# Edge-feature matmuls of a graph attention layer as interleaved pairs of chunks on two row tiles

## Chip, cores and metric

The kernel runs on one core of a Trainium2 chip. The metric is the device time of one execution in microseconds (us); the time before is the median of three runs. TensorE has a granted clock with two levels in the trace, 1.0 (2.4 GHz) and 0.5 (1.2 GHz); a figure between them is a mean over a stretch. Below, a stretch at the upper level is called warm, one at the lower level cold.

## What is computed

One graph attention layer over 12,500 nodes and 400,000 edges that are sorted by destination; all data are fp32. Cut to what matters here:

```python
h = relu(layernorm(x))                                  # [12500, 128]
x_proj = concat([h[src], efeats], 1) @ W_proj.T + b     # [400000, 128], 4 heads of 32
e = sum(x_proj * attn_vec, -1)                          # [400000, 4]
ex = exp(e - segment_max(e, dst)[dst])
alpha = ex / segment_sum(ex, dst)[dst]
h_neigh = segment_sum(x_proj * alpha, dst)              # [12500, 128]
out = x + layernorm(relu((h_neigh + h) @ W_out.T + b_out)) * gamma + beta
```

`efeats` has 64 features per edge, so the part of `x_proj` that comes from the edges is a matmul that contracts over only 64 rows.

## The kernel before

A first stage projects all nodes once into a table of rows of 132 numbers (128 projected features and 4 attention logits) in DRAM. The main loop then takes the edges in 125 periods `s` of 25 tiles of 128 edges. The tiles of a period form 9 chunks: eight of three tiles (`CT = 3`) and a last one of a single tile.

Per period and chunk `c` the engines do this, and each engine runs an order written out by hand:

- GpSimd (POOL, `gathers`, L403) gathers 128 table rows per tile into the buffer `G[q]`, one of two. Before the gathers of a chunk it waits until the sums of that chunk, two periods back, have read the buffer.
- SyncE (SP, `loads`) brings the period's edge features `ef` (64 partitions, 3,200 edges, 800 KB) with one DMA (L309), and small index arrays.
- TensorE (PE) multiplies the edge features by `we` (`edge_part`, L491), a tile at a time as 64 x 128 by 64 x 132, into one of two PSUM banks, `e_ps[0]` or `e_ps[1]`.
- VectorE (DVE) adds that bank to the gathered rows (`add_chunk`, L711). Later it weights the rows by the attention (`weight`, L841), and adds the sums to the accumulator `U` (`accumulate`, L861).
- TensorE sums the weighted rows per destination (`sums`, L539), two matmuls of 128 x 128 by 128 x 133 per tile, into three PSUM banks in turn. A fp32 matmul stands in the trace as two entries, so a full chunk of sums has 12 entries and a full chunk of edge matmuls has 6.
- ScalarE (ACT) builds the selection matrices for the sums (L1039, L1045).

The loop is pipelined by hand: `period(s)` runs over nine steps `c` = 0 to 8. In step `c` the sums, the weights and the accumulation belong to older periods (chunk `c + 3` of `s - 2` for `c` < 6, chunk `c - 6` of `s - 1` from step 6 on), the add belongs to chunk `c` of `s`, and the attention of `s - 1` is worked off in steps 0 to 5. In a step TensorE takes: the sums, then the edge matmuls of the *next* chunk `c + 1` (in step 8 those of chunk 0 of the next period), then the piece of attention, if there is one. The edge matmuls of chunk `c + 1` wait for the add of chunk `c - 1` only, as there are two banks. In a step DVE takes: the accumulation of tile 0, the weights for the next step, the accumulation of tile 1, the add of chunk `c`, the accumulation of tile 2, with pieces of attention in between. The sums of a tile wait until the accumulation three tiles back has freed their bank.

Pieces of attention in TensorE's order: transposes in steps 0 (L501), 1 (L506), 2 (L512) and 4 (L517, L522), and in step 5 a small matmul (L525) that waits for DVE's last operation of that step. After step 5 DVE loads 25 offsets into registers (in `offsets`) before it rescales (L827 to L834).

Of the kernel before, what the change touches and what calls it, by code (L numbers as in the profile page):

```python
# [22 lines left out]
P = 128  # L23
# [8 lines left out]
SE = TILES * P  # L32
CT = 3
CHUNKS = -(-TILES // CT)
LAG = 6
BIG = 1.0e30
EPS = 1e-5
# [13 lines left out]
def gnn_layer(nc, x, meta, seg, dq, ef, w_nat, w_t, b_proj, attn, wo_t, b_out, gamma, beta, out):  # L51
# [12 lines left out]
    with ExitStack() as ctx:  # L64
# [17 lines left out]
        UC = max((BLK + 1) * UW, NC * TW)  # L82
        U = sb("U", [P, UC])
        h = sb("h", [P, NC * D])
        WK = max(2 * TILES * UW + 2 * SE, 4 * SE + 1, NC * D)
        work = sb("work", [P, WK])
        G = [work[:, q * TILES * UW:(q + 1) * TILES * UW].rearrange("p (t w) -> p t w", w=UW) for q in range(2)]
        ef_sb = [work[0:ED, 2 * TILES * UW + q * SE:2 * TILES * UW + (q + 1) * SE] for q in range(2)]
        ncrel_all = sb("ncrel_all", [P, TILES, NS])
        boff = [sb(f"boff{q}", [1, TILES], I32) for q in range(2)]  # L90
        meta_sb = [sb(f"meta{q}", [P, 3 * TILES], I32) for q in range(2)]
# [30 lines left out]
        tri = sb("tri", [P, P])  # L122
        iota = sb("iota", [P, 2 * P])
        wx = sb("wx", [P, TW])
        we = sb("we", [ED, TW])
        wnat = sb("wnat", [P, D + ED])
        ablk = sb("ablk", [P, HEADS])
        bcol = sb("bcol", [P, 1])
# [123 lines left out]
        x_piece = [max(i for i in range(len(x_cuts) - 1) if x_cuts[i] <= g * GRP) for g in range(NG)]  # L252
        s_x = [sem(f"s_x{i}") for i in range(len(x_cuts) - 1)]
        t_cuts = sorted(set(range(0, NG, 5)) | {NG - 1, NG})
        WLOADS = 9

        dq_v = work[:, 0:SE + 1].bitcast(I32)
        st_v = work[:, SE + 1:2 * SE + 1]
# [28 lines left out]
        @block.sync  # L287
        def _(sp):
            for i in range(len(x_cuts) - 1):
                if x_cuts[i + 1] == NC:  # L290
                    sp.wait_ge(s_h0, 1)
                load_nodes(sp, h, x_cuts[i], x_cuts[i + 1], s_x[i])
                if i == 1:
                    sp.wait_ge(s_w, 16 * WLOADS)
                    sp.dma_start(dq_v[0:NS, :], dq).then_inc(s_dq, 16)

            def loads(s, q):

                peel = isinstance(s, int)
                if not peel or s >= 2:  # L300
                    sp.wait_ge(s_add, (s - 1) * CHUNKS)
                    settle(sp)
                    sp.wait_ge(s_id, (s - 1) * 2)
                settle(sp)
                sp.dma_start(meta_sb[q][:], meta[bass.ds(s, 1)].rearrange("o p m -> (o p) m")).then_inc(s_meta[q], 16)
                if not peel or s >= 2:
                    sp.wait_ge(s_e, (s - 1) * CHUNKS)
                settle(sp)
                sp.dma_start(ef_sb[q], ef[bass.ds(s, 1)].rearrange("o d e -> (o d) e")).then_inc(s_ef[q], 16)  # L309
                if not peel or s >= 2:  # L310
                    sp.wait_ge(s_acc, (s - 1) * TILES)
                if peel and s == 0:
                    sp.wait_ge(s_boff, 16)
                settle(sp)
                sp.dma_start(boff[q][:], boff_dram[bass.ds(s, 1), :]).then_inc(s_off[q], 16)
                if not peel or s >= 2:
                    sp.wait_ge(s_r, (s - 1) * 5)
                    settle(sp)
                    sp.wait_ge(s_cut, (s - 1) * 4)
                settle(sp)  # L320
                sp.dma_start(seg_sb[q][:], seg[bass.ds(s, 1)].rearrange("o r e -> (o r) e")).then_inc(s_seg_in[q], 16)


            sp.wait_ge(s_seg, 6)
            sp.dma_start(boff_dram, boffs[0:NS, :]).then_inc(s_boff, 16)

            for g0, g1 in zip(t_cuts, t_cuts[1:]):
                sp.wait_ge(s_tab, g1)
                c0, c1 = g0 * GRP, min(g1 * GRP, NC)
                sp.dma_start(cols_of(table, c0, c1), cols_in(U, c0, c1, TW)).then_inc(s_tout, 16)  # L330

            sp.wait_ge(s_segt, 1 + NBT)
            loads(0, 0)
            loads(1, 1)

            sp.wait_ge(s_u0, 1)
            sp.dma_start(cols_of(neigh, 0, NC), cols_in(U, 0, NC)).then_inc(s_z, 16)
            with nc.Fori(0, TURNS, engines=(sp.engine,), hint_back_edge=True) as k:
                for j in range(UNROLL):
                    loads(k * UNROLL + 2 + j, j % 2)  # L340
            for s in LEFT:
                loads(s, s % 2)

            sp.wait_ge(s_agg, NT)
            sp.wait_ge(s_add, NS * CHUNKS)
            load_nodes(sp, work, 0, FULL, s_xd)
            if NC > FULL:
                sp.wait_ge(s_w0, 1)
                load_nodes(sp, work, FULL, NC, s_xd)
            STORE_LAG = 6  # L350
            for g in range(NG + STORE_LAG):
                if g < NG:


                    if g * GRP < BLK:
                        sp.wait_ge(s_sca[g % 4], 16 * scattered(g))
                    if g >= 4:
                        sp.wait_ge(s_yT, g - 3)
                    c0, k = group(g)
                    sp.dma_start(cols_in(U, c0, c0 + k), cols_of(neigh, c0, c0 + k)).then_inc(s_zin[g % 4], 16)  # L360
                if g >= STORE_LAG:
                    j = g - STORE_LAG
                    c0, k = group(j)
                    sp.wait_ge(s_res, 3 * (j + 1))
                    full = min(k, FULL - c0)
                    if full > 0:
                        sp.dma_start(cols_of(out, c0, c0 + full), cols_in(res[j % 3], 0, full)).then_inc(s_out[j % 3], 16)
                    if full < k:
                        sp.dma_start(out[FULL * P:N, :],
                                     res[j % 3][0:N - FULL * P, full * D:k * D]).then_inc(s_out[j % 3], 16)  # L370
            for i in range(3):
                sp.wait_ge(s_out[i], 16 * sum(count_nodes(group(j)[0], sum(group(j))) for j in range(i, NG, 3)))
# [53 lines left out]
        def _(pe):  # L426
# [2 lines left out]

            pe.matmul(ps[7][:, 0:HEADS], wnat[:, 0:D], ablk[:], start=True, stop=True)  # L430
            pe.matmul(ps[7][0:ED, 4:4 + HEADS], wnat[:, D:D + ED], ablk[:], start=True, stop=True)
            pe.wait_ge(s_wc, 2)
            pe.matmul(ps[7][:, 8:8 + HEADS], bwide[:], ablk[:], start=True, stop=True).then_inc(s_aw, 1)

# [44 lines left out]
            pe.wait_ge(s_segc, NBT)  # L479
            pe.wait_ge(s_tab, NG)  # L480

            def edge_part(s, q, turn, c):

                peel = isinstance(s, int)
                if c == 0:
                    pe.wait_ge(s_ef[q], (turn + 1) * 16)
                if not peel or s * CHUNKS + c >= 2:
                    pe.wait_ge(s_add, s * CHUNKS + c - 1)
                bank = e_ps[(q * CHUNKS + c) % 2]
                for i, t in enumerate(chunk_tiles(c)):  # L490
                    mm = pe.matmul(bank[:, i * TW:(i + 1) * TW], ef_sb[q][:, t * P:(t + 1) * P], we[:],  # L491
                                   start=True, stop=True)
                mm.then_inc(s_e, 1)

            def attention(u, step):
# [50 lines left out]
            def period(s, q, turn, new=True, att=True, old=True, cur=True, more=True):  # L546

                for c in range(CHUNKS):
                    if c < LAG and old:
                        pe_slot[0] = q  # L550
                        sums(s - 2, c + CHUNKS - LAG)
                    if c >= LAG and cur:
                        pe_slot[0] = 1 - q
                        sums(s - 1, c - LAG)
                    if new and c + 1 < CHUNKS:
                        edge_part(s, q, turn, c + 1)
                    if more and c + 1 == CHUNKS:
                        edge_part(s + 1, 1 - q, turn + q, 0)
                    if att and c in (0, 1, 2, 4, 5):
                        attention(s - 1, {0: 0, 1: 1, 2: 2, 4: 3, 5: 4}[c])  # L560

            edge_part(0, 0, 0, 0)
            period(0, 0, 0, att=False, old=False, cur=False)
            period(1, 1, 0, old=False)
            with nc.Fori(0, TURNS, engines=(pe.engine,), hint_back_edge=True) as k:
# [32 lines left out]
        def _(dve):  # L598
# [4 lines left out]
            def weight_columns(step):  # L603
# [6 lines left out]
                if step == 1:  # L610
                    dve.wait_ge(s_aw, 1)
                    dve.tensor_copy(wx[:, D:TW], ps[7][:, 0:HEADS]).then_inc(s_wc, 1)
                    dve.tensor_copy(we[:, D:TW], ps[7][0:ED, 4:4 + HEADS]).then_inc(s_wc, 1)
                    dve.tensor_copy(bias[:, D:TW], ps[7][:, 8:8 + HEADS]).then_inc(s_wc, 1)
                    dve.wait_ge(s_wc, 5)

# [88 lines left out]
            def add_chunk(s, q, turn, c):  # L705
# [3 lines left out]
                dve.wait_ge(s_e, s * CHUNKS + c + 1)  # L709
                rows = G[q][:, ts[0]:ts[-1] + 1, 0:TW]  # L710
                dve.tensor_tensor(rows, rows,  # L711
                                  e_ps[(q * CHUNKS + c) % 2][:, 0:len(ts) * TW].rearrange("p (t w) -> p t w", w=TW),
                                  ALU.add).then_inc(s_add, 1)

            def node_ids(s, q):
# [255 lines left out]
        def _(act):  # L971
# [5 lines left out]
            act.dma_start(bcol[:], b_proj.rearrange("a d -> d a")).then_inc(s_w, 16)  # L977
            act.dma_start(wnat[:], w_nat).then_inc(s_w, 16)
            act.dma_start(wx[:, 0:D], w_t[0:D, :]).then_inc(s_w, 16)
            act.dma_start(we[:, 0:D], w_t[D:D + ED, :]).then_inc(s_w, 16)  # L980
            act.dma_start(bias[:, 0:D], b_proj.to_broadcast([P, D])).then_inc(s_w, 16)
            act.dma_start(wo[:], wo_t).then_inc(s_wd, 16)
            act.dma_start(bo[:], b_out).then_inc(s_wd, 16)
# [159 lines left out]
```

## Time and profile before

| | |
|---|---|
| Time, median of 3 runs | 4317.66 us (4316.97 to 4332.02) |
| Profiled execution, span from first to last instruction | 4329.8 us |
| Busy: PE, DVE, POOL, ACT | 3628.9, 3110.1, 3084.7, 2395.0 us |
| Granted TensorE clock, mean | 0.814 |

The profile is of one execution. The span is 12.1 us longer than the median and 2.2 us shorter than the longest of the three runs. A row of the timeline gives the start in us, the length in us, the engine, the line, what is written and read, how many instructions were merged, and in square brackets the idle time before it with its releaser. A row of the waits gives the engine and line, who released it, and then total us, number and longest.

### The profile page before, as it was taken

What the parts mean: (1) busy time and instruction counts of PE and PEld (TensorE: products, weight loads), DVE (VectorE), ACT (ScalarE), POOL (GpSimd) and SP (SyncE); (2) the same over time, 40 slices, a digit from 0 to 9 for tenths busy, and PEclk for the clock granted to TensorE, in tenths of its full rate; (3) what the DMA queues carried; (4) which work ended last, traced back from release to release, by engine and by line L of the source; (5) the groups of instructions that cost most, each with busy time, mean ns of one, the idle gap of its engine ahead of it and who ended that gap; (6) DMA issues with size and microseconds to landing.
All of it is one profiled execution on the core that took longest, in us unless ns stands there. A gap on an engine that the chain in (4) does not pass through costs nothing.

```text
span 4329.8 us, 90216 instructions
## 1 busy us (share of the span) xinstructions
PE 3628.9 (84%) x21236; PEld 3160.5 (73%) x21236; DVE 3110.1 (72%) x9489; ACT 2395.0 (55%) x5081; POOL 3084.7 (71%) x3232
## 2 busy tenths in 40 slices
PE   4688888888888888888888888888888888888868
PEld 3577777777777777777777777777777777777757
DVE  6577777777777777777777777777777777777755
ACT  5355555555555555555555556555555555555534
POOL 0777777777777777777777777777777777777655
PEclk9678878877888888878887888888878788788878
DMA  5533333333333333333333333333333333333244
GB/s 134 150 80 88 77 78 86 78 78 86 77 80 85 79 87 81 83 83 78 88 79 80 87 79 87 79 88 79 82 84 79 85 79 78 87 79 85 68 117 122
DMA packets 204876, 374.56 MB, mean 87 GB/s; under 512 B 74705, under 2 KB 138850, under 8 KB 196495
## 3 DMA queue, kind: packets, MB, share of 16 engines
q0 software_dynamic: 103136, 217.81, 20.9%
q1 hardware_dynamic: 100202, 154.02, 14.9%
q14 instruction: 235, 1.93, 0.2%
q10 hardware_dynamic: 1282, 0.46, 0.1%
q8 instruction: 21, 0.34, 0.0%
HBM read 346.20 MB, written 25.88 MB: 86 GB/s over the span
## 4 chain that ended last, share of the span: by engine, by line
PE 46%; issue 15%; DVE 13%; DMA 10%; POOL 10%; DVEq 3%; ACT 1%; POOLq 0%; SPq 0%; ACTq 0%
PE ps L539 29%; PE ps L491 12%; POOL work L403 9%; DMA work<-table_dram,meta 9%; DVE U L861 5%; DVE ext L764 1%; DVE work L841 1%; DVEq L848 1%; DVE work L711 1%; DVEq L861 1%; DVE suf L750 1%; DVE ccomp L777 1%; DVE carry L773 1%; PE ps L525 1%; POOL neigh_dram L420 1%
## 5 line engine op out<-in xcount | busy, mean ns | idle before, releaser
L403 POOL DMA_INDIRECT work<-table_dram,meta x3125 | 2955.9, 946 | 1088.5 <-issue 917.9
L539 PE MATMUL ps<-work,selmem 128*128 128x133 f32 x12500 | 2188.3, 334 | 197.9 <-DVE U L861 98.4
L539 PEld LDWEIGHTS ps<-work,selmem 128*128 128x128 f32 x12500 | 1930.2, 233 | 337.9 <-DVE U L861 252.6
L861 DVE TENSOR_TENSOR U<-U,ps 128x266 f32 x3125 | 1327.4, 425 | 628.2 <-PE ps L539 536.5
L1045 ACT ACTIVATE selmem<-selmem 128x768 f32<-128x768 f32 x1125 | 895.3, 796 | 1302.0 <-PE ps L539 1275.8
L1039 ACT ACTIVATE selmem<-iota,ncrel 128x256 f32<-128x256 f32 x3125 | 1354.6, 493 | 1.3 <-issue 1.3
L491 PE MATMUL ps<-we,work 64*128 64x132 f32 x6250 | 1197.3, 332 | 38.0 <-DVE work L711 26.5
L491 PEld LDWEIGHTS ps<-we,work 64*128 64x128 f32 x6250 | 952.3, 222 | 224.6 <-issue 103.7
L711 DVE TENSOR_TENSOR work<-work,ps 128x396 f32<-128x396 f32 x1125 | 590.3, 525 | 190.4 <-DMA work<-table_dram,meta 186.1
L841 DVE TENSOR_TENSOR work<-work,ps 128x384 f32<-128x384 f32 x1125 | 576.3, 512 | 0.0
L525 PE MATMUL ps<-r,hot 1*128 1x4 f32 x250 | 60.9, 312 | 165.9 <-DVE r L817 163.1
L525 PEld LDWEIGHTS ps<-r,hot 1*128 1x128 f32 x250 | 50.0, 247 | 192.6 <-DVE r L817 189.1
L512 PE MATMUL ps<-ident,ccomp 1*100 1x1 f32 x250 | 28.6, 181 | 192.2 <-DVE ccomp L777 192.2
L827 DVE TENSOR_SCALAR fac<-ps 128x4 f32<-128x4 f32 x125 | 20.3, 162 | 226.7 <-issue 226.7
L512 PEld LDWEIGHTS ps<-ident,ccomp 1*100 1x100 f32 x250 | 21.6, 125 | 213.1 <-issue 213.1
L420 POOL DMA_INDIRECT neigh_dram<-U,rowi x98 | 122.0, 1245 | 75.4 <-DVE U L937 46.1
L1062 ACT ACTIVATE rr<-dr 1x4 f32<-1x4 f32 x125 | 25.5, 204 | 243.9 <-DVE dr L812 188.4
L1059 ACT ACTIVATE pt<-dd 100x128 f32<-100x128 f32 x125 | 38.7, 310 | 172.5 <-DVE dd L794 172.5
L620 DVE BATCH_NORM_STATS2 stats<-selmem 128x6 f32<-128x128 f32 x98 | 21.4, 281 | 84.0 <-ACT selmem L1096 84.0
L582 PE MATMUL ps<-ident,h 128*128 128x128 f32 x196 | 45.4, 320 | 35.0 <-DMA U<-neigh_dram 35.0
L1053 ACT COPY lc<-work 128x100 f32<-128x100 f32 x125 | 45.8, 366 | 47.6 <-DVE work L711 46.4
L764 DVE COPY ext<-ps 1x400 f32<-1x400 f32 x125 | 69.3, 554 | 0.0
(110 smaller groups left out, 1945.6 us busy)
## 6 DMA issues: line engine op xcount, KB each, us to landing
work<-in_ef SPq DMA_DIRECT2D x125, 800.0 KB
work<-table_dram,meta POOLq DMA_INDIRECT x3125
seg<-in_seg SPq DMA_DIRECT2D x125, 50.8 KB
neigh_dram<-U SPq DMA_DIRECT2D x1, 6272.0 KB, 25.4
U<-neigh_dram SPq DMA_DIRECT2D x24, 256.0 KB, 2.9
out_h<-selmem SPq DMA_DIRECT2D x24, 256.0 KB, 2.3
table_dram<-U SPq DMA_DIRECT2D x4, 1320.0 KB, 6.7
meta<-in_meta SPq DMA_DIRECT2D x125, 37.5 KB
```

What stands on the lines that cost most here:

```text
L403: pool.indirect_dma_start(G[q][:, t, 0:TW], None, table, bass.IndirectOffsetOnAxis(ap=meta_sb[q][:, t:t + 1], axis=0)).then_inc(s_gat[q][c ...
L420: pool.indirect_dma_start(neigh, bass.IndirectOffsetOnAxis(ap=rowi[:, b:b + 1], axis=0), U[:, b * UW:b * UW + D], None, bounds_check=N - 1 ...
L491: mm = pe.matmul(bank[:, i * TW:(i + 1) * TW], ef_sb[q][:, t * P:(t + 1) * P], we[:], start=True, stop=True)
L512: mm = pe.transpose(sm_ps[0:GH, 400 + i:401 + i], ccomp[0:1, i * GH:(i + 1) * GH], ident[0:1, 0:1])
L525: pe.matmul(sm_ps[:, 404:404 + HEADS], hot[0:1, :], r1[0:1, :], start=True, stop=True).then_inc(s_rf, 1)
L539: mm = pe.matmul(agg_ps[t % 3][:, b * UW:(b + 1) * UW], sel[cc % 3][:, t - cc * CT, b * P:(b + 1) * P], G[pe_slot[0]][:, t, :], start=True ...
L711: dve.tensor_tensor(rows, rows, e_ps[(q * CHUNKS + c) % 2][:, 0:len(ts) * TW].rearrange("p (t w) -> p t w", w=TW), ALU.add).then_inc(s_add, 1)
L764: dve.tensor_copy(ext[0:1, :, :, 1:TILES + 1], sm_ps[0:1, 0:4 * GH].rearrange("o (k h t) -> o k h t", k=4, h=HEADS)).then_inc(s_car, 1)
L841: dve.tensor_tensor(rows, rows, w.unsqueeze(3).to_broadcast([P, len(ts), HEADS, HD]), ALU.mult).then_inc(s_f, 1)
L861: dve.tensor_tensor(two, two, agg_ps[t % 3][:, 0:2 * UW], ALU.add).then_inc(s_acc, 1)
L1039: act.activation(dist[par][:, i, :], iota[:], ACT.Abs, bias=ncrel[q][:, t:t + 1]).then_inc(s_dist, 1)
L1045: act.activation(sel[cc % 3][:, 0:len(ts), :], dist[par][:, 0:len(ts), :], ACT.Relu, bias=1.0, scale=-1.0).then_inc(s_sel, 1)
```

## The change

The 64 feature rows of the edges were in partitions 0 to 63. Now the even chunks are in partitions 0 to 63 and the odd chunks in partitions 64 to 127, and `we` is there twice. Chunks are handled in four pairs (`edge_pair`): even chunk on the upper row tile of TensorE into bank 0, odd chunk on the lower row tile into bank 1, tile by tile in turn. The ninth chunk, of one tile, is done alone (`edge_rest`). The pair of chunks 2g and 2g + 1 waits for the adds of all chunks before it. Pairs stand at the end of steps 1, 3 and 5, behind that step's attention, and for the next period's first pair at the end of step 8; the single tile stands at the end of step 7. The edge features come with three DMAs in place of one, in runs of 384 edges (1,536 bytes) per feature.

```diff
-            def edge_part(s, q, turn, c):
-                peel = isinstance(s, int)
-                if c == 0:
-                    pe.wait_ge(s_ef[q], (turn + 1) * 16)
-                if not peel or s * CHUNKS + c >= 2:
-                    pe.wait_ge(s_add, s * CHUNKS + c - 1)
-                bank = e_ps[(q * CHUNKS + c) % 2]
-                for i, t in enumerate(chunk_tiles(c)):
-                    mm = pe.matmul(bank[:, i * TW:(i + 1) * TW], ef_sb[q][:, t * P:(t + 1) * P], we[:],
-                                   start=True, stop=True)
+            def edge_tile(q, c, i):
+                b, g = c % 2, c // 2
+                rows = slice(b * ED, (b + 1) * ED)
+                cols = slice((g * CT + i) * P, (g * CT + i + 1) * P)
+                return pe.matmul(e_ps[b][:, i * TW:(i + 1) * TW], ef_sb[q][rows, cols], we[rows, :], start=True, stop=True)
+
+            def edge_pair(s, q, turn, g):
+                if g == 0:
+                    pe.wait_ge(s_ef[q], (turn + 1) * 48)
+                if not isinstance(s, int) or s * CHUNKS + 2 * g > 0:
+                    pe.wait_ge(s_add, s * CHUNKS + 2 * g)
+                for i in range(CT):
+                    low = edge_tile(q, 2 * g, i)
+                    high = edge_tile(q, 2 * g + 1, i)
+                low.then_inc(s_e, 1)
+                high.then_inc(s_e, 1)
+
+            def edge_rest(s, q):
+                pe.wait_ge(s_add, s * CHUNKS + 2 * PAIRS - 1)
+                for i, t in enumerate(chunk_tiles(2 * PAIRS)):
+                    mm = edge_tile(q, 2 * PAIRS, i)
                 mm.then_inc(s_e, 1)
...
-                    if new and c + 1 < CHUNKS:
-                        edge_part(s, q, turn, c + 1)
-                    if more and c + 1 == CHUNKS:
-                        edge_part(s + 1, 1 - q, turn + q, 0)
                     if att and c in (0, 1, 2, 4, 5):
                         attention(s - 1, {0: 0, 1: 1, 2: 2, 4: 3, 5: 4}[c])
-
-            edge_part(0, 0, 0, 0)
+                    if new and c % 2 and c // 2 + 1 < PAIRS:
+                        edge_pair(s, q, turn, c // 2 + 1)
+                    if new and c == 2 * PAIRS - 1:
+                        edge_rest(s, q)
+                    if more and c + 1 == CHUNKS:
+                        edge_pair(s + 1, 1 - q, turn + q, 0)
+
+            edge_pair(0, 0, 0, 0)
...
-                sp.dma_start(ef_sb[q], ef[bass.ds(s, 1)].rearrange("o d e -> (o d) e")).then_inc(s_ef[q], 16)
+                edges = ef[bass.ds(s, 1)].rearrange("o d e -> (o d) e")
+                paired = edges[:, 0:2 * PAIRS * CT * P].rearrange("d (g b e) -> d g b e", b=2, e=CT * P)
+                for b in range(2):
+                    sp.dma_start(ef_sb[q][b * ED:(b + 1) * ED, 0:PAIRS * CT * P].rearrange("d (g e) -> d g e", e=CT * P),
+                                 paired[:, :, b, :]).then_inc(s_ef[q], 16)
+                sp.dma_start(ef_sb[q][0:ED, PAIRS * CT * P:EW], edges[:, 2 * PAIRS * CT * P:SE]).then_inc(s_ef[q], 16)
```

Outside the loop the change adds one weight load (`we` a second time) and one small matmul in the first stage.

## Rows read from the trace of the kernel before

**Rows 1.** The page: busy time by engine, its share of the span, and instructions.
```profile
PE 3628.9 (84%) x21236; PEld 3160.5 (73%) x21236; DVE 3110.1 (72%) x9489; ACT 2395.0 (55%) x5081; POOL 3084.7 (71%) x3232
```

**Rows 2.** The page's groups: busy us, mean ns of one; idle before, releaser.
```profile
L403 POOL DMA_INDIRECT work<-table_dram,meta x3125 | 2955.9, 946 | 1088.5 <-issue 917.9
...
L491 PE MATMUL ps<-we,work 64*128 64x132 f32 x6250 | 1197.3, 332 | 38.0 <-DVE work L711 26.5
```

**Rows 3.** The waits of the whole span: total us, times, longest.
```profile
POOL work L403 <- issue: 917.9, 2786, 57.3
DVE U L861 <- PE ps L539: 536.5, 685, 2.7
...
DVE work L711 <- DMA work<-table_dram,meta: 186.1, 143, 4.7
...
POOL work L403 <- PE ps L539: 165.4, 322, 3.9
```

**Rows 4.** Timeline of POOL, one gather that waits for nothing.
```profile
2007.37 0.95 POOL L403 DMA_INDIRECT work<-table_dram,meta  x1 [0.30 <-issue]
```

**Rows 5.** Timeline of PE in one period, steps 0, 3, 4 and 5.
```profile
2010.46 1.63 PE L539 MATMUL ps<-work,selmem 128*128 128x133 f32 x12
2012.02 0.94 PE L491 MATMUL ps<-we,work 64*128 64x132 f32 x6
2012.89 0.32 PE L501 MATMUL ps<-ident,lc 128*100 128x128 f32 x1
...
2022.14 1.68 PE L491 MATMUL ps<-we,work 64*128 64x132 f32 x6
2023.75 3.03 PE L539 MATMUL ps<-work,selmem 128*128 128x133 f32 x12
2026.71 1.59 PE L491 MATMUL ps<-we,work 64*128 64x132 f32 x6
...
2031.11 0.38 PE L525 MATMUL ps<-r,hot 1*128 1x4 f32 x2 [1.20 <-DVE r L817]
```

**Rows 6.** Timeline of DVE, same period: adds of steps 8, 1, 3; first accumulations.
```profile
2010.24 0.28 DVE L711 TENSOR_TENSOR work<-work,ps 128x132 f32<-128x132 f32 x1
...
2011.32 0.43 DVE L861 TENSOR_TENSOR U<-U,ps 128x266 f32 x1 [0.36 <-PE ps L539]
...
2013.80 0.43 DVE L861 TENSOR_TENSOR U<-U,ps 128x266 f32 x1 [0.42 <-DVE U L861]
...
2015.57 0.56 DVE L711 TENSOR_TENSOR work<-work,ps 128x396 f32<-128x396 f32 x1
...
2016.68 0.43 DVE L861 TENSOR_TENSOR U<-U,ps 128x266 f32 x1 [0.20 <-PE ps L539]
...
2023.01 0.54 DVE L711 TENSOR_TENSOR work<-work,ps 128x396 f32<-128x396 f32 x1
...
2025.14 0.43 DVE L861 TENSOR_TENSOR U<-U,ps 128x266 f32 x1 [0.53 <-PE ps L539]
...
2029.17 0.43 DVE L861 TENSOR_TENSOR U<-U,ps 128x266 f32 x1 [1.73 <-PE ps L539]
...
2030.90 0.15 DVE L817 TENSOR_SCALAR r<-rr 1x4 f32<-1x4 f32 x1
...
2033.88 0.43 DVE L861 TENSOR_TENSOR U<-U,ps 128x266 f32 x1
```

**Rows 7.** Two stretches of that period: us; PE, PEld, DVE, ACT, POOL busy; clock; DMA.
```profile
2010.40:2020.10 9.70, 8.08 (x63) 7.01 (x61) 8.61 (x23) 6.63 (x15) 7.26 (x9) 1.00 0.21 52
2020.10:2031.10 11.00, 9.73 (x48) 8.56 (x48) 7.49 (x26) 3.83 (x9) 8.27 (x9) 0.69 0.22 56
```

**Rows 8.** DMA queue q1 while edge features load (64) and index arrays load (254).
```profile
q1 hardware_dynamic: 64, 0.82, 93.1%
...
q1 hardware_dynamic: 254, 0.09, 19.2%
```

**Rows 9.** What SP's queue waited for, whole span: total us, times, longest.
```profile
SPq L284 <- DVE U L861: 3519.2, 121, 47.4
```

More of the change, by code:

```diff
@@ L34 @@
 CHUNKS = -(-TILES // CT)
+PAIRS = CHUNKS // 2
+EW = (TILES - PAIRS * CT) * P
 LAG = 6
@@ L84, in gnn_layer @@
         h = sb("h", [P, NC * D])
-        WK = max(2 * TILES * UW + 2 * SE, 4 * SE + 1, NC * D)
+        WK = max(2 * TILES * UW + 2 * EW, 4 * SE + 1, NC * D)
         work = sb("work", [P, WK])
         G = [work[:, q * TILES * UW:(q + 1) * TILES * UW].rearrange("p (t w) -> p t w", w=UW) for q in range(2)]
-        ef_sb = [work[0:ED, 2 * TILES * UW + q * SE:2 * TILES * UW + (q + 1) * SE] for q in range(2)]
+        ef_sb = [work[:, 2 * TILES * UW + q * EW:2 * TILES * UW + (q + 1) * EW] for q in range(2)]
         ncrel_all = sb("ncrel_all", [P, TILES, NS])
@@ L124, in gnn_layer @@
         wx = sb("wx", [P, TW])
-        we = sb("we", [ED, TW])
+        we = sb("we", [2 * ED, TW])
         wnat = sb("wnat", [P, D + ED])
@@ L254, in gnn_layer @@
         t_cuts = sorted(set(range(0, NG, 5)) | {NG - 1, NG})
-        WLOADS = 9
+        WLOADS = 10
         dq_v = work[:, 0:SE + 1].bitcast(I32)
@@ L431, in _ @@
             pe.matmul(ps[7][0:ED, 4:4 + HEADS], wnat[:, D:D + ED], ablk[:], start=True, stop=True)
+            pe.matmul(ps[7][ED:2 * ED, 4:4 + HEADS], wnat[:, D:D + ED], ablk[:], start=True, stop=True)
             pe.wait_ge(s_wc, 2)
@@ L612, in weight_columns @@
                     dve.tensor_copy(wx[:, D:TW], ps[7][:, 0:HEADS]).then_inc(s_wc, 1)
-                    dve.tensor_copy(we[:, D:TW], ps[7][0:ED, 4:4 + HEADS]).then_inc(s_wc, 1)
+                    dve.tensor_copy(we[:, D:TW], ps[7][:, 4:4 + HEADS]).then_inc(s_wc, 1)
                     dve.tensor_copy(bias[:, D:TW], ps[7][:, 8:8 + HEADS]).then_inc(s_wc, 1)
@@ L711, in add_chunk @@
                 dve.tensor_tensor(rows, rows,
-                                  e_ps[(q * CHUNKS + c) % 2][:, 0:len(ts) * TW].rearrange("p (t w) -> p t w", w=TW),
+                                  e_ps[c % 2][:, 0:len(ts) * TW].rearrange("p (t w) -> p t w", w=TW),
                                   ALU.add).then_inc(s_add, 1)
@@ L979, in _ @@
             act.dma_start(wx[:, 0:D], w_t[0:D, :]).then_inc(s_w, 16)
-            act.dma_start(we[:, 0:D], w_t[D:D + ED, :]).then_inc(s_w, 16)
+            act.dma_start(we[0:ED, 0:D], w_t[D:D + ED, :]).then_inc(s_w, 16)
+            act.dma_start(we[ED:2 * ED, 0:D], w_t[D:D + ED, :]).then_inc(s_w, 16)
             act.dma_start(bias[:, 0:D], b_proj.to_broadcast([P, D])).then_inc(s_w, 16)
```

## The prediction

> **What bounds the kernel now.** I read the page first, then its groups, the waits, and last the timeline of one period. The page shows PE busy 84% of the span, DVE 72%, POOL 71% [rows 1]. That looks like a kernel bound by PE, but the groups say otherwise. A gather takes POOL 0.946 us, and POOL's idle time before gathers is 1088.5 us, put down mostly to "issue", which is the engine's own pace [rows 2]. A gather that waits for nothing comes 0.30 us after the one before it [rows 4]. So 25 gathers cost 25 x 1.246 = 31.15 us, whatever else happens. All gathers together, without the first wait of 57.3 us [rows 3], take 2955.9 + 1088.5 - 57.3 = 3987 us, or 31.9 us per period. POOL is thus held up by only 0.75 us per period, 94 us in all: that is the most that any change of PE's work can win while the gathers stay as they are. The wait that does it is POOL's for the sums of PE [rows 3].
>
> The second loop is PE with DVE: sums, accumulation, add, next edge matmuls. In it DVE waits 536.5 us for sums (4.3 per period) and 186.1 us for gathers (1.5 per period) [rows 3]. Without its waits for gathers this loop would take 31.9 - 1.5 = 30.4 us, a little less than POOL's 31.15. Two loops of nearly one length share the time, so lengthening the second by more than 0.75 us shows.
>
> **What the pair removes on PE.** A full chunk of sums has 12 entries in 1.63 us, a full chunk of edges has 6 in 0.94 us: 0.115 us per entry warm; cold 3.03 and 1.59: 0.24 us [rows 5]. From the start of a warm edge chunk to the next operation it is 0.87 us (2012.02 to 2012.89), that is 6 x 0.115 plus 0.18 for the way in and out of it [rows 5]. Cold it is 1.61 us (2022.14 to 2023.75), or 0.17 beside the entries; I use 0.18 for both. Edge matmuls are visited nine times per period now and five times after: 4 x 0.18 = 0.7 us less. There are 6250 edge entries, 50 per period [rows 2].
>
> Whether the two row tiles run side by side, no row shows, as all edge matmuls of before use the same 64 rows. The nearest rows are those entries: a pair costs at best what one chunk costs (6 entries) and at worst what two cost (12). An instruction stream in order, with two entries of the even chunk and then two of the odd one, lets the second of one tile run with the first of the other; the last has no partner. I take 7 entry times, near the lower end: 7 x 0.115 + 0.18 = 0.99 us warm, 1.86 cold. Serial it would be 1.56 and 3.06. Over four pairs that takes 20 entry times off PE, 2.3 us warm and 4.8 cold.
>
> The entries of one tile follow each other at 0.115 us, one after the other [rows 5]. The Trainium skill, page "TensorEngine Tiling (Array Packing)", section "Key Properties", says that different tiles can execute weight loads and matmuls in parallel; by that rule the pair is the short one and the time is my forecast, without it the time is that of the serial rival below. No run so far shows which.
>
> **What the order adds.** Before, edges for chunk c + 1 needed the add of c - 1, a step old; PE waited for adds 26.5 us in the whole span, 0.2 us per period [rows 2]. Now a pair fills both banks, so it needs the add of the very step in which it stands. Behind it in PE's queue are the sums of the next step, and for those DVE waits with its first accumulation, POOL with its gathers, and ACT with its selection buffers. I walk this through the period of rows 5 to 7. From the start of sums to DVE's first accumulation there lie 0.86 us warm (2010.46 to 2011.32) and 1.39 cold (2023.75 to 2025.14) [rows 5, 6]. With 0.06 us from the add's end to PE (as from DVE's end at 2030.90 + 0.15 to PE's start at 2031.11 [rows 5, 6]), a pair puts 0.06 + 0.99 + 0.86 = 1.9 us warm, 0.06 + 1.86 + 1.39 = 3.3 us cold between an add and the next step's first accumulation.
>
> Step 8 to 0, warm: the add ends at 2010.52, the accumulation moves from 2011.32 to 2012.43, 1.1 us late [rows 6]. Step 0 has no edges any more and so PE catches up; DVE's own work from 2011.32 takes 2.06 us (to 2013.80 less its 0.42 of waiting), so the next first accumulation is at 2014.5 instead of 2013.80, 0.7 late. Step 1 to 2: the add, 0.7 late, ends at 2016.83; accumulation at 2018.73 instead of 2016.68, 2.05 late. Step 2 is a chain on DVE that ends in PE's second transposes; it passes the 2.05 on. Step 3 to 4: the add ends at 2023.55 + 2.05 = 2025.6, the accumulation follows 1.9 or 3.3 later, at 2027.5 or 2028.9, so 2.4 late if warm, 3.8 if cold [rows 6]. In step 4 the edges are gone, which DVE had waited for (1.73 us at 2029.17 [rows 6]), so the lateness falls to some 0.4 warm, 2.6 cold. Step 5 to 6: the pair goes between the matmul at 2031.11 and the sums; DVE is meanwhile loading its offsets until the rescale and would accumulate only at 2033.88 [rows 6]. L525 ends at 2031.5. Warm, 2031.5 + 0.99 + 0.86 = 2033.35 is hidden there; cold, 2031.5 + 1.86 + 1.39 = 2034.75 is not, and costs 0.8. This cover is the one that ends if DVE's offsets got shorter, at most 1.9 us warm per period.
>
> So the walk gives +0.4 us warm and +3.4 cold. The clock of steps 3 to 5 was 0.69, about 60% at the lower level, after 1.00 in steps 0 to 2 [rows 7]: 0.4 x 0.4 + 0.6 x 3.4 = +2.2 us. This period is a hard one, since PE made DVE wait only 0.2 to 0.4 us in steps 0 to 2; the mean of 4.3 us per period says that PE is often the later one there, and then the removed entries count at once. The other bound is a loop that is PE's alone: -(2.3 + 0.7) = -3.0 us. Between -3.0 and +3.4 I take +1.6: nearer to the walk, which comes from the real order, with something off for periods in which PE was late. The loop of PE and DVE then takes 30.4 + 1.6 = 32.0 us and passes POOL.
>
> **The feature load.** 64 packets of 12,800 bytes keep the engines 93.1% busy for 3.7 us: 0.86 us each [rows 8], and a gather that falls between them lands late. The same bytes in 512 pieces of 1,536 plus 64 of 512 cost by bytes 0.10 us per piece, with the 0.023 us of a small packet (19.2% of 16 x 1.9 us over 254 [rows 8]) on top 0.13: 3.3 to 4.2 us in all, against 3.4. The first of it is needed at the end of step 8, three steps after the issue, so the load stays hidden; if it did not, each period would lose what the load is late, at most the 0.8 us by which it may grow. A gather now waits behind a small piece only, which takes between nothing and all of the 1.5 us off DVE's gather waits; with a slower loop most of them vanish anyway. I leave 0.3 us. SP issues two more DMAs, and behind them stand its waits for DVE, 3519.2 us in total [rows 9]: no cost. The added weight load and small matmul, once each, lie within a microsecond.
>
> **Sum.** 32.0 + 0.3 = 32.3 us per period against 31.9, +0.35 to 0.4 us x 125 = some +45 us. The profiled execution had a span of 4329.8 us, so 4375 of its like; the median of runs is 12.1 us lower: 4317.66 + 45 = 4362.
>
> **Rivals.** *Faster, POOL's floor.* If PE is the late one in most steps, or the clock stays warm with fewer edges in the cold stretch, the walk's +0.4 is the whole cost, 30.8 us is below POOL, and the finer load removes the disturbances: 31.15 + 0.15 = 31.3 us, -0.6 x 125 = -75: 4243. For it: 4.3 us of waits for sums per period, five visits in place of nine. Against it: most of these waits stand behind chains of DVE and not behind edges.
>
> *Even.* An increase of +1.0 to +1.3 gives 31.7 to 32.0 us: 4296 to 4339.
>
> *Serial, the change doesn't do what it says.* If the two row tiles take turns, a pair takes 12 entry times. The same walk gives 1.3, 3.2, 4.1 warm and 6.0 cold, ending at +2.1 warm and +7 cold at the step to 6; discounted as before, +3.5. The loop takes 33.9 us, with 0.3 for gathers 34.2, +2.3 x 125 = +288: 4605. This decides as soon as a pair costs more than about 9 entry times.
>
> *Two banks at once.* That belongs to the price above and is no case of its own. The trace shows edges for one bank while DVE reads the other, with hardly a wait [rows 2]. The Trainium skill, same page, section "Gotcha 1: PSUM Pressure", says that different row tiles must not use one PSUM bank at the same time; that is why a pair takes both banks and none is left to run ahead. By edges that could still run a step ahead the sum would be the faster rival's.
>
> **Numbers.** Forecast, row tiles overlap and the tight wait costs somewhat more than is won (4340 to 4430): 0.41. Faster: 0.25. Even: 0.14. Serial or nearly (4430 to 4640): 0.20. What a measurement of this kernel can tell from no change is about 0.5%, 22 us. Faster by more than that 0.26, within it 0.17, slower 0.57. The range goes from 4255 (some of the faster case is below) to 4600 (half of the serial case): about 0.8 in it. The likeliest case's own range is 4340 to 4430.
>
> **What the profile after would show.** Pairs overlap: the 12 edge entries of a pair take 0.9 to 1.1 us warm, and PE's busy time falls by 250 to 450 us (20 entry times and four ways in and out, 125 times, less what idles); serial: 1.6 us and hardly any fall. The tight wait: a new wait of the edge matmuls for the add, several tenths at each of four places, 100 us or more in total, and DVE's waits for sums up from 536.5 us. The first accumulations of steps 2 and 4 wait 1.3 us and more, those of steps 1 and 5 nearly nothing. POOL's waits for sums rise from 165.4 us if I am right and fall below 110 us if the faster rival is. DVE's waits for gathers fall from 186.1 us. The feature load shows as about 576 packets. The forecast is wrong if PE warms: its mean clock, 0.814, should stay within 0.76 to 0.84; outside it the walk's weights are off. It is wrong as well if the overlap is none, or if the gathers land late because of the many small packets.

## The result and the profile after

The changed kernel takes 4425.35 us (median of 4 runs, 4416.24 to 4432.64) against 4317.32 us (median of 4) for the kernel before on the same chip. The ratio is 1.0247, 95% interval 1.0226 to 1.0267: slower by 2.5%. The profiled execution has a span of 4424.0 us, 94.2 us more than that of before.

The page of the changed kernel, its busy line and the groups that answer to [rows 1, 2]:

```profile
PE 3052.6 (69%) x21238; PEld 2652.8 (60%) x21238; DVE 3106.4 (70%) x9489; ACT 2399.4 (54%) x5081; POOL 3091.8 (70%) x3232
...
L410 POOL DMA_INDIRECT work<-table_dram,meta x3125 | 2964.1, 949 | 1177.2 <-issue 881.3
...
L495 PE MATMUL ps<-we,work 64*128 64x132 f32 x6250 | 656.0, 342 | 367.8 <-DVE work L734 355.9
```

PE works 576 us less than before (3628.9 to 3052.6), and the edge entries alone are busy 656.0 us in place of 1197.3. The kernel is slower all the same. Edge matmuls, which waited for adds for 26.5 us, now wait for 355.9. Each period takes (2964.1 + 1177.2 - 57.3) / 125 = 32.67 us, against 31.9: 0.77 us x 125 = 96 us, the whole difference of the spans (94.2 us). Nothing outside the loop counts. The medians differ by 108 us, because the profiled execution of before has a span some 12 us above its median and that of the changed kernel does not.

The waits of the changed kernel over the whole span, which answer to [rows 3]:

```profile
POOL work L410 <- issue: 881.3, 2692, 57.3
DVE U L884 <- PE ps L560: 779.9, 717, 2.7
...
PE ps L495 <- DVE work L734: 355.9, 375, 9.4
...
POOL work L410 <- PE ps L560: 287.3, 405, 4.7
...
DVE work L734 <- DMA work<-table_dram,meta: 60.2, 54, 3.6
```

DVE waits for sums 243 us more (536.5 to 779.9), 1.95 us per period, and for gathers 126 us less (186.1 to 60.2), 1.0 per period. POOL, whose waits for sums rise from 165.4 to 287.3, is held up by the slower loop.

The timeline of the changed kernel shows the place. First steps 1 and 2, where the clock is at its upper level (1.00 in the windows further down), then steps 3 and 4, at the lower:

```profile
2015.94 0.56 DVE L734 TENSOR_TENSOR work<-work,ps 128x396 f32<-128x396 f32 x1
...
2016.55 0.94 PE L495 MATMUL ps<-we,work 64*128 64x132 f32 x12 [0.22 <-DVE work L734]
...
2017.43 1.63 PE L560 MATMUL ps<-work,selmem 128*128 128x133 f32 x12
...
2018.28 0.43 DVE L884 TENSOR_TENSOR U<-U,ps 128x266 f32 x1 [1.44 <-PE ps L560]
...
2024.67 0.54 DVE L734 TENSOR_TENSOR work<-work,ps 128x396 f32<-128x396 f32 x1
...
2025.27 1.69 PE L495 MATMUL ps<-we,work 64*128 64x132 f32 x12 [0.94 <-DVE work L734]
...
2026.89 2.59 PE L560 MATMUL ps<-work,selmem 128*128 128x133 f32 x12
...
2028.27 0.43 DVE L884 TENSOR_TENSOR U<-U,ps 128x266 f32 x1 [2.07 <-PE ps L560]
```

Read it from top to bottom. The add ends at 2016.50, the pair starts 0.05 us later, its 12 entries take 0.94 us, exactly what 6 took before [rows 5], the sums start at 2017.43, and DVE accumulates at 2018.28 after 1.44 us of idling. Cold, the same chain takes from 2025.21 to 2028.27, with 2.07 us of idling. So the row tiles overlap in full, and the pair is nevertheless long enough to stop DVE.

The idle time of DVE before the first accumulation of each step, whatever ended it, averaged from the traces over 108 periods of each kernel (us per period; a dash is 0.04 or less):

```
step                      6     7     8     0     1     2     3     4     5
before                 0.05  0.07  0.40  1.18  0.67  0.33  1.03  0.27  0.95
after                  0.56   -    0.20  1.69  0.21  1.44  1.01  1.35  0.29
e2  pairs, one tile    1.51   -    0.20  2.21  0.23  2.39  1.04  2.68  0.62
e4  pairs moved        0.05   -    0.21  0.88  0.23  0.25  0.98   -    0.21
e8  pair 6,7 moved     0.05   -    0.20  1.71  0.22  1.44  0.99  1.20  0.31
e9  pairs 2-5 moved    0.45   -    0.22  1.98  0.26  0.20  1.00   -    0.20
e10 two tight waits    0.05  0.06  0.36  1.02  0.54  1.94  1.08  1.22  1.15
```

Lateness comes in at steps 0, 2, 4 and 6, right behind the four pairs (+0.5, +1.1, +1.1, +0.5), and part of it is given back at steps 1 and 5, where PE has fewer edge entries ahead than before (-0.5, -0.7), and at step 8 (-0.2). Together that is +1.8 us per period.

### The profile page after: what moved, and what is told of

It is laid out like the page before. It is cut to its first block and busy times, and to the rows that moved or that the text cites. A ratio compares the mean times of both kernels' runs of the same rounds, so it can differ in the third digit from the quotient of the medians.

```text
span 4424.0 us, 90831 instructions
## 1 busy us (share of the span) xinstructions
PE 3052.6 (69%) x21238; PEld 2652.8 (60%) x21238; DVE 3106.4 (70%) x9489; ACT 2399.4 (54%) x5081; POOL 3091.8 (70%) x3232
## 5 line engine op out<-in xcount | busy, mean ns | idle before, releaser
L410 POOL DMA_INDIRECT work<-table_dram,meta x3125 | 2964.1, 949 | 1177.2 <-issue 881.3
L560 PE MATMUL ps<-work,selmem 128*128 128x133 f32 x12500 | 2072.0, 325 | 186.2 <-DVE work L864 122.8
L560 PEld LDWEIGHTS ps<-work,selmem 128*128 128x128 f32 x12500 | 1851.5, 226 | 362.1 <-DVE U L884 178.0
L884 DVE TENSOR_TENSOR U<-U,ps 128x266 f32 x3125 | 1329.5, 425 | 855.2 <-PE ps L560 779.9
L495 PE MATMUL ps<-we,work 64*128 64x132 f32 x6250 | 656.0, 342 | 367.8 <-DVE work L734 355.9
L495 PEld LDWEIGHTS ps<-we,work 64*128 64x128 f32 x6250 | 514.3, 229 | 473.6 <-DVE work L734 435.1
L734 DVE TENSOR_TENSOR work<-work,ps 128x396 f32<-128x396 f32 x1125 | 589.2, 524 | 64.4 <-DMA work<-table_dram,meta 60.2
L527 PE MATMUL ps<-ident,pre 100*1 100x100 f32 x125 | 30.8, 247 | 136.1 <-DVE suf L773 136.1
L527 PEld LDWEIGHTS ps<-ident,pre 100*1 100x1 f32 x125 | 9.9, 79 | 160.2 <-issue 154.1
```

The costliest lines, as they stand in the source:

```text
L410: pool.indirect_dma_start(G[q][:, t, 0:TW], None, table, bass.IndirectOffsetOnAxis(ap=meta_sb[q][:, t:t + 1], axis=0)).then_inc(s_gat[q][c ...
L495: return pe.matmul(e_ps[b][:, i * TW:(i + 1) * TW], ef_sb[q][rows, cols], we[rows, :], start=True, stop=True)
L560: mm = pe.matmul(agg_ps[t % 3][:, b * UW:(b + 1) * UW], sel[cc % 3][:, t - cc * CT, b * P:(b + 1) * P], G[pe_slot[0]][:, t, :], start=True ...
L734: dve.tensor_tensor(rows, rows, e_ps[c % 2][:, 0:len(ts) * TW].rearrange("p (t w) -> p t w", w=TW), ALU.add).then_inc(s_add, 1)
L884: dve.tensor_tensor(two, two, agg_ps[t % 3][:, 0:2 * UW], ALU.add).then_inc(s_acc, 1)
```

## Experiments

Theory A: the wait for the add of the same step, with the pair and the next sums behind it, costs the time, and everything behind that wait on PE counts in full. Rivals: the layout and its DMA pieces; the mere amount of PE's work; a spread or a different place. "Before" in the ratios is the kernel before on the same chip.

**e1: the tight wait alone.** In the kernel before:

```diff
-                    pe.wait_ge(s_add, s * CHUNKS + c - 1)
+                    pe.wait_ge(s_add, s * CHUNKS + c - (c % 2))
```

> The kernel before with one edit: the edge matmuls of chunks 0, 2, 4, 6 and 8 wait for the add of the chunk just ahead of them, as the pairs do, in place of the one before that. No pairs, no second row tile, one DMA for the features. Theory A (the tight wait is what costs): as slow as the changed kernel or slower, 4400 to 4520 us, and a new wait of the edge matmuls for the add of over 200 us in total. Rival B (the cost comes from the layout, the small DMA pieces or the new place behind the attention): 4310 to 4345 us.

Measured: 4856.88 us, ratio 1.1283 (1.124 to 1.1325). The waits of this kernel:

```profile
DVE U L861 <- PE ps L539: 1275.9, 1122, 3.1
...
PE ps L491 <- DVE work L711: 814.6, 601, 8.1
POOL work L403 <- PE ps L539: 710.9, 449, 5.4
```

Rival B falls: one number in a wait, with no pairs, no second row tile and the old DMA, costs more than the whole change. It was far above my range as well. There are five such places here, not four, and the steps between keep their edge matmuls, so PE gains nothing there. Two of the five also hold attention behind the wait, which the changed kernel issues ahead of it. So e1 shows that a tight wait can cost this much, not how much of the change's cost is the wait.

**e2: order and waits of the change, one row tile.** The changed order on the layout of before; the tile that the changed kernel takes on partitions 64 to 127 is here on 0 to 63:

```diff
+            def edge_tile(q, c, i):
+                t = c * CT + i
+                return pe.matmul(e_ps[c % 2][:, i * TW:(i + 1) * TW], ef_sb[q][:, t * P:(t + 1) * P], we[:], start=True, stop=True)
```

> The changed kernel's order and waits on the layout of before: pairs of chunks in partitions 0 to 63 on one row tile, one DMA. It prices the overlap of the row tiles. Theory A with full overlap in the changed kernel (a pair of 12 entries in 0.94 us there, 1.6 us here): 4560 to 4720 us. Rival: if what matters is only the wait and not how long the pair takes behind it, 4420 to 4450 us.

Measured: 4907.43 us, ratio 1.1388 (1.1352 to 1.1423). Timeline of PE in this kernel, one warm pair:

```profile
2015.74 1.61 PE L486 MATMUL ps<-we,work 64*128 64x132 f32 x12 [0.92 <-DVE work L725]
2017.29 1.63 PE L551 MATMUL ps<-work,selmem 128*128 128x133 f32 x12
```

The pair takes 1.55 us from its start to the next sums, 0.88 in the changed kernel. The overlap of the row tiles is therefore worth 4907 - 4425 = 482 us, and the new order without it costs 596. The change is the difference of two large numbers. The mean granted clock is 0.778 in e1 and 0.785 in e2, against 0.814 before, so their losses hold time at the lower level as well as waits; no run separates the two.

**e3: the layout alone.** Order, waits and banks of before; odd chunks in partitions 64 to 127, three DMAs:

```diff
+                b, g = c % 2, c // 2
+                rows = slice(b * ED, (b + 1) * ED)
+                cols = slice((g * CT + i) * P, (g * CT + i + 1) * P)
+                return pe.matmul(e_ps[(q * CHUNKS + c) % 2][:, i * TW:(i + 1) * TW], ef_sb[q][rows, cols], we[rows, :], start=True, stop=True)
```

> The order and the waits of before on the layout of the change: odd chunks in partitions 64 to 127, three DMAs in 1,536-byte runs, one chunk at a time. Theory A: 4285 to 4320 us, the gathers' lateness behind the feature load smaller, DVE's waits for gathers below 100 us. Rival C (the layout and its small pieces cost): over 4345 us with DVE's waits for gathers above 186 us.

Measured: 4290.28 us, ratio 0.9947 (0.9926 to 0.9968). The time is theory A's, and the layout costs nothing. DVE's waits for gathers were forecast below 100 us and are 197.6, a miss. That DVE simply waits there when POOL's pace is the bound is an argument, not shown by this run. What fell is DVE's wait for sums, to 458.2 us.

**e4: the pairs moved.** The changed kernel, but a pair stands behind the second tile of the next step's sums:

```diff
                     mm.then_inc(s_agg, 1)
+                    if edges is not None and t - cc * CT == 1:
+                        edge_pair(*edges)
...
-                    if new and c % 2 and c // 2 + 1 < PAIRS:
-                        edge_pair(s, q, turn, c // 2 + 1)
...
-                    if more and c + 1 == CHUNKS:
-                        edge_pair(s + 1, 1 - q, turn + q, 0)
```

> The changed kernel with each pair moved from the end of a step to behind the second tile of the next step's sums, so that DVE has an accumulation, weights and a second accumulation to do while the pair waits for the add and runs. Theory A: the stall is covered, DVE's waits for sums fall from 780 to under 500 us, POOL's pace is the bound: 4235 to 4300 us. Rival D (PE and its sums are late anyway, or the pairs only move the stall to the third accumulation): 4380 us or more.

Measured: 4263.33 us, ratio 0.9893 (0.9861 to 0.9926). Groups, waits and a stretch of the timeline of this kernel:

```profile
L410 POOL DMA_INDIRECT work<-table_dram,meta x3125 | 2964.7, 949 | 1015.3 <-issue 873.0
```
```profile
DVE work L734 <- DMA work<-table_dram,meta: 307.7, 256, 3.6
DVE U L884 <- PE ps L560: 291.6, 468, 2.7
```
```profile
2011.78 0.54 DVE L734 TENSOR_TENSOR work<-work,ps 128x396 f32<-128x396 f32 x1
...
2012.38 0.94 PE L495 MATMUL ps<-we,work 64*128 64x132 f32 x12
2012.44 0.43 DVE L884 TENSOR_TENSOR U<-U,ps 128x266 f32 x1
...
2013.25 0.41 DVE L884 TENSOR_TENSOR U<-U,ps 128x266 f32 x1
...
2013.26 0.72 PE L560 MATMUL ps<-work,selmem 128*128 128x133 f32 x4
...
2013.43 0.95 POOL L410 DMA_INDIRECT work<-table_dram,meta  x1 [0.30 <-issue]
2013.59 0.27 DVE L864 TENSOR_TENSOR work<-work,ps 128x128 f32<-128x128 f32 x1
...
2013.86 0.43 DVE L884 TENSOR_TENSOR U<-U,ps 128x266 f32 x1
```

The pair still starts right behind the add (2012.32 to 2012.38), but DVE now has sums ready and accumulates at 2012.44, 2013.25 and 2013.86 while it runs. DVE waits 291.6 us for sums in place of 779.9. The period is (2964.7 + 1015.3 - 57.2) / 125 = 31.38 us, 0.23 us above the 25 gathers' own 31.15. This is 162 us below the changed kernel, by the order of instructions alone, and 1.1% below the kernel before.

**e5: the DMA pieces alone.** The kernel before with three DMAs in runs of 1,536 bytes, all to partitions 0 to 63:

```diff
-                sp.dma_start(ef_sb[q], ef[bass.ds(s, 1)].rearrange("o d e -> (o d) e")).then_inc(s_ef[q], 16)
...
+                for b in range(2):
+                    sp.dma_start(into[:, :, b, :], paired[:, :, b, :]).then_inc(s_ef[q], 16)
+                sp.dma_start(ef_sb[q][:, n:SE], edges[:, n:SE]).then_inc(s_ef[q], 16)
```

> The kernel before with the feature load alone changed: three DMAs in runs of 1,536 bytes, all into partitions 0 to 63. If the small gain of the layout (0.9947) comes from the load, this shows 4285 to 4300 us. If it comes from chunks that alternate between the two row tiles, this shows 4305 to 4325 us.

Measured: 4300.8 us, ratio 0.9969 (0.995 to 0.9988). It lies between the two expectations, and its interval overlaps that of e3. The pieces bring a small gain, and DVE's waits for sums are 457.2 us, as low as in e3; whether the alternating halves add to the gain stays open.

**e6: pairs one tile earlier** (`== 0` in place of `== 1` in the edit of e4).

> The changed kernel with each pair behind the first tile of the next step's sums, in place of the second. Theory A, by the walk: after the add DVE has the third accumulation, one accumulation and the weights to do, about 1.2 us, and the second tile's sums come 1.9 us after the add, so about half of the stall stays: 4275 to 4350 us, DVE's waits for sums between those of the two others (292 and 780 us). Rival D (any place ahead of the next sums' end does equally): within 10 us of 4263.

Measured: 4268.01 us, ratio 0.9889 (0.9852 to 0.9926). By its time this is what rival D forecast, no difference from e4, and below theory A's range. DVE's waits for sums are 399.9 us, 108 more than in e4, so some stall is there as theory A said, but the waits for gathers are smaller in turn (210.5 against 307.7). POOL's period is (2956.1 + 1024.2 - 57.5) / 125 = 31.38 us again. Once POOL's pace is reached, a further stall of DVE that fits into its slack is free. I had priced the stall and forgotten the floor under it.

**e7: pairs moved, one row tile** (the edit of e4 on e2).

> Pairs behind the second tile of the next step's sums, but on one row tile in partitions 0 to 63 with one DMA: the fourth corner beside the changed kernel (4425), the same on one row tile (4907) and the moved pairs (4263). Theory A: what stands behind the tight wait counts in full, what is covered counts less, so the overlap is worth clearly less here than its 482 us there: 4350 to 4550 us. Rival E (PE's work is the bound by itself): the same 480 us, 4700 to 4780.

Measured: 4387.24 us, ratio 1.0169 (1.013 to 1.0207). The four corners:

```
                                 one row tile   two row tiles   overlap is worth
pairs at the end of a step          4907.4         4425.4            482.1
pairs inside the next sums          4387.2         4263.3            123.9
the move is worth                    520.2          162.0
```

Rival E falls: PE does the same work in either row, and the overlap is worth a quarter as much once DVE has something to do meanwhile. The columns differ in the feature load too, one DMA against three, which by e5 is worth 0.3%, some 14 us.

**e8: only the pair of chunks 6 and 7 moved.**

```diff
+INNER = (6,)
```

> The changed kernel with only the pair of chunks 6 and 7 moved, from behind the attention of step 5 into the sums of step 6. The prediction had this pair nearly hidden by DVE's loading of offsets; the trace of the changed kernel shows 0.5 us per period more waiting there. Theory A: 0 to 60 us won, 4365 to 4425 us. Rival F (the pair costs more by holding back the sums that release POOL's first gather of a period): 4300 to 4350 us, with POOL's waits for sums down by 80 us or more.

Measured: 4427.04 us, ratio 1.0263 (1.0226 to 1.0301): nothing won. Rival F falls. The wait at the first accumulation of step 6 goes from 0.56 to 0.05 us (table), but 0.34 us appear at the third accumulation of the same step, whose sums now stand behind the pair, and the waits for gathers rise from 60.2 to 77.5 us: this stall only moved.

**e9: only the pairs of chunks 2 to 5 moved** (`INNER = (2, 4)`).

> The changed kernel with the pairs of steps 2 and 4 alone moved into those steps' sums; the pairs of steps 0 and 6 stay. In the changed kernel DVE waits 1.44 and 1.35 us at the first accumulations of steps 2 and 4. Theory A: these two places are the larger part of the loss, and without them POOL's pace is nearly reached: 4265 to 4320 us. Rival G (the loss is spread over all four places, so half stays): 4335 to 4370 us.

Measured: 4260.71 us, ratio 0.9899 (0.9867 to 0.9931), a little below even theory A's range. Two of the four moves give all that four give. Steps 0 and 6 still make DVE wait 1.98 and 0.45 us (table), and it costs nothing, since POOL's period is (2955.9 + 1020.5 - 57.3) / 125 = 31.35 us. Rival G falls.

**e10: two tight waits in the kernel before.**

```diff
-                    pe.wait_ge(s_add, s * CHUNKS + c - 1)
+                    pe.wait_ge(s_add, s * CHUNKS + c - (0 if c in (2, 4) else 1))
```

> The kernel before with the tight wait at two places alone: the edges of chunks 2 and 4 wait for the adds of chunks 1 and 3. All else is as before. Theory A: 1.1 us at each, 2.2 us per period, of which POOL's pace and the gathers' lateness cover about 0.7 to 1.5: 4400 to 4500 us. Rival H (the 545 us of the five tight waits come from one of the other three): 4320 to 4370 us.

Measured: 4531.36 us, ratio 1.0529 (1.0496 to 1.0562), 31 us above theory A's range. The waits of this kernel:

```profile
DVE U L861 <- PE ps L539: 844.0, 794, 3.2
...
PE ps L491 <- DVE work L711: 383.7, 255, 8.4
```

Two waits cost twice what the whole change costs. The table says why: +1.6 and +0.95 us at steps 2 and 4 (+1.1 and +1.1 in the changed kernel), but hardly anything given back at steps 1 and 5, where PE still has its edge matmuls. At step 2 the first transposes of the attention stand behind the wait as well, 0.34 us in the trace (2027.14 to 2027.48), which the changed kernel has ahead of it. Rival H falls.

**e11: pairs not interleaved.** In the changed kernel:

```diff
                 for i in range(CT):
                     low = edge_tile(q, 2 * g, i)
+                for i in range(CT):
                     high = edge_tile(q, 2 * g + 1, i)
```

> The changed kernel with the tiles of a pair not interleaved: three of the even chunk, then three of the odd one, on the same row tiles, waits and places. If the interleaving is what lets the row tiles overlap, a pair has 10 to 12 entry times (1.2 to 1.4 us warm from first to last) and the time is 4700 to 4900 us. Rival I (TensorE runs the two row tiles side by side in whatever order they come): 6 to 7 entry times and 4415 to 4440 us.

Measured: 4613.32 us, ratio 1.0716 (1.0687 to 1.0745), between both expectations. Timeline of PE in this kernel:

```profile
2027.90 1.27 PE L495 MATMUL ps<-we,work 64*128 64x132 f32 x12 [0.92 <-DVE work L735]
2029.10 1.63 PE L561 MATMUL ps<-work,selmem 128*128 128x133 f32 x12
```

From pair to sums it is 1.20 us; less 0.18 for the way in and out, that is 8.9 entry times of 0.115. So the order of issue decides how much overlaps: 6 entry times interleaved, 9 in turn, 12 on one row tile. With the same tight wait the times are 4425, 4613 and 4907 us: some 65 us for each of the first 2.9 entry times, 95 for each of the other 3.1. With four pairs in 125 periods one entry time is 500 x 0.115 = 58 us warm and 120 cold. The measured 65 and 95 lie between, as they would if what stands behind the tight wait counts in full: theory A's second half. No run gives the pairs banks of their own, so that no tight wait is needed; that the wait is at the root rests on e1, e10 and the moved pairs.

## Why the prediction missed

The direction and the mechanism were as the runs show them. The size was not: forecast +45 us, measured +108. Point by point:

- **What bounds the kernel.** Two loops of nearly one length, POOL's 31.15 us and PE's with DVE: held. In e4, e6 and e9 the period sits on POOL's pace, 31.35 to 31.38 us.
- **The overlap.** I took 7 entry times; it is 6, the lower bound. The Trainium skill, page "TensorEngine Tiling (Array Packing)", section "Key Properties", has the tiles run in parallel; the trace agrees, with 12 entries in the 0.94 us that 6 took. Taken alone, that error makes the forecast too slow. The busy time of PE fell by 576 us, more than the forecast 250 to 450; 541 us of it are the edge entries.
- **The tight wait.** From add to accumulation I had 1.9 us warm and 3.3 cold; measured are 2016.50 to 2018.28 = 1.8 and 2025.21 to 2028.27 = 3.1. It held, and so did the order of the steps: waits at 0, 2 and 4, relief at 1 and 5.
- **The step that failed: "Between -3.0 and +3.4 I take +1.6", and beside it "I leave 0.3 us".** Both terms of the sum were 0.2 us too small. The loop without its waits for gathers went from 30.4 to 32.67 - 0.48 = 32.2 us, +1.8 in place of +1.6 (DVE's waits for sums rose by 1.95). The waits for gathers left 0.48 in place of 0.3. Together that is 0.38 us x 125 = 48 of the missing 63 us. Some 5 more come from the rounding of 0.4 x 125 to 45, and some 12 from the profiled execution of before, whose span was that much above the median.
- **How +1.6 came so near to +1.8: by luck.** The walk had given +2.2, and I took 0.6 off for periods in which PE was late already, without a row that priced it. The same walk with 6 entry times gives 0 warm and +2.7 cold, by its weights +1.6, with no discount at all. So a pair taken too long and a discount without a source cancelled. The period that I walked was no mean one either: DVE waited there 0.36 us at step 0 and 1.73 at step 5, on average 1.18 and 0.95 (table). The walk therefore has +1.1 at step 0 and -1.5 at step 5, measured +0.5 and -0.7, and these two cancel as well. This is arithmetic and not shown by a run.
- **The gathers.** I left 0.3 us of waits; it is 60.2 / 125 = 0.48. My reason was wrong too: the finer feature load doesn't let the last gathers of a period through. The row of queue q1 in the DMA view of the changed kernel, over 5.2 us of one load (packets, MB, share of 16 engines):

```profile
q1 hardware_dynamic: 595, 0.81, 77.8%
```

  That is 0.109 us per packet, between my 0.10 and 0.13. The pieces of 1,536 bytes take 4.4 us from first to last packet start, on average over the trace, against 3.45 for the one DMA before; I had 3.3 to 4.2 for the whole load. The last three gathers of a period still land 3.3 to 4.3 us after their issue, as before (3.6 to 4.1), where undisturbed ones need 2.2. That DVE waits less for them because it is later itself is argued; e4, e6 and e9, which run at POOL's pace, have 207.2 to 307.7 us of such waits.
- **The subtraction.** 32.3 - 31.9 is a small difference between a forecast and a measured period: two terms off by 0.2 us each, 0.6% of the period, make it 0.77 in place of 0.4. The range (4255 to 4600) had allowed for that, the single number had not.
- **The cover at step 6.** I had the pair hidden behind DVE's loading of offsets when warm and 0.8 us late when cold (34.75 - 33.88 is 0.87). The trace of the changed kernel shows such a cold one:

```profile
2034.80 0.16 DVE L850 TENSOR_SCALAR fac<-ps 128x4 f32<-128x4 f32 x1 [1.82 <-issue]
...
2036.35 0.43 DVE L884 TENSOR_TENSOR U<-U,ps 128x266 f32 x1 [0.89 <-PE ps L560]
```

  The mean is 0.56 us, and by e8 it gives nothing back when the pair is moved.
- **Two banks at once.** The same page of the Trainium skill, section "Gotcha 1: PSUM Pressure", has row tiles keep to different banks. That takes both banks for a pair, but it didn't decide the time: e4 keeps the rule and the wait, and is faster than before. What decided was what stood behind the wait.
- **The serial rival.** Forecast 4605, measured in e2 4907. Its walk had +2.1 warm and +7 cold, 5.0 by the clock's shares, and I cut it to +3.5; the loop grew by about 6 ((2965.8 + 1649.5 - 57.2) / 125 = 36.5 us per period, 0.2 of it waits for gathers). Here nothing offset the discount, and it failed in the open. The walk itself was short too: e2's trace has the lower level in 72% of steps 3 to 5, where I took 60%.
- **The clock.** I had asked for a mean between 0.76 and 0.84; it is 0.855, outside. The weights of the walk are not where it moved: over the 108 periods, steps 3 to 5 are at the lower level for 52% of their time before and 53% in the changed kernel (I took 60%). Steps 7, 8 and 0 are what warmed, from 31% to 3%. The walk has no term for that; what it gave back was not measured by itself.

## What to carry to other kernels

When an edit makes an instruction wait for something newer, price it from the end of what it waits for, through everything queued behind it, to the first use by the engine that is waited for, and don't discount that walk by feel: where the period you walk may not be typical, average the waits of each step over many periods. A sum that comes near the measured one can still be two errors that cancel; check its terms one by one. Then look for work of the waiting partner that could be issued ahead: here two tiles of sums in front of the pair turned +2.5% into -1.1% (e4). And know the floor: as soon as another loop sets the pace, half of the repair (e9) is worth all of it.

## What the runs showed of the hardware that I had not expected

fp32 matmuls with 64 rows on two row tiles overlap entirely: starts of neighbouring entries of the two tiles lie 7 ns apart (median over the trace), and 12 entries take as long as 6. It depends on the order of issue: with three tiles of one and then three of the other they still overlap in part, 8.9 entry times.

PE's mean granted clock rose while its work fell: 0.814 with 3628.9 us busy before, 0.855 with 3052.6 in the changed kernel, 0.876 in e4; e2, with 3695.8 us, has 0.785. The instructions are nearly the same number in all of them, and an entry takes longer at the lower level, so busy time and clock are not independent. Windows of the changed kernel (us; busy of PE, PEld, DVE, ACT, POOL; clock; DMA), to set beside [rows 7]:

```profile
2011.70:2021.50 9.80, 4.88 (x42) 4.11 (x42) 7.96 (x21) 4.56 (x10) 7.58 (x8) 1.00 0.25 56
2021.50:2032.80 11.30, 7.62 (x45) 6.79 (x43) 7.56 (x28) 4.08 (x9) 8.51 (x9) 0.68 0.25 54
```

The stretch at 1.00 has PE busy for half of it, where before it was busy 8.08 of 9.70 us at the same clock; the stretch with the lower level follows PE's longest waits of the period, in both kernels. Why the share of the lower level fell from 37% to 29% of the span stays open.
